# Low parts of the second weights subtracted on POOL, between its indirect transfers, in place of on DVE

## Chip, cores and metric

One Trainium2 (trn2) chip, one core of it. The metric is the device time of one execution in microseconds. All times come from runs on that chip or from the trace of one profiled execution of the kernel before.

## What is computed

Inputs are x (2 x 2048 x 512, float32) and a short context (2 x 77 x 512). The reference, cut to what matters here:

```python
x = x + cross_attention(layernorm(x), ctx)          # 16 heads, 77 keys
h = layernorm(x)
q = (h @ Wq)                                        # retrieval queries, 4 heads, two halves
sc, ix = top_k(q . keys, 8)                         # 64 keys a half
scores, pk = top_k(sums of both halves, 8)          # 32 experts a token out of 2048
w = silu(h . down_embed[idx]) * softmax(scores)
experts = sum(w * up_embed[idx])
mlp = silu(h @ Wg + bg) * (h @ Wu + bu) @ Wd + bd   # 512 -> 2048 -> 512
x = x + mlp + experts
```

The 4096 tokens go through both layers. The experts are not gathered: for each tile of tokens a dense table of 2048 experts x 512 tokens is made in DRAM with the softmax share of each chosen expert at its place and zero elsewhere, and the expert layer is then computed like a second MLP with 2048 hidden units, multiplied by this table.

## The kernel before, in words

Tokens go in 8 tiles of 512 (`NST`), each of four sub-tiles of 128. For each tile there are 32 blocks (`NB`) of 128 hidden units: 16 MLP blocks, then 16 expert blocks; 256 in all, in the order `ORDER`. Each float32 weight and activation is split into a high part (made by ACT as a rounded copy) and a low part (the difference), and a product takes three matmuls: high by high, high by low, low by high (`three`, lines 334 to 337).

A block n has segments, each of two halves: "first" (gate sums), for MLP blocks also "second" (up sums), and "project". In the slot "project" of block n PE does the projection of block n-2. So an MLP block has six half-segments or places, an expert block four. `STEPS` (made by `interleave`, which spends costs and credits at trace time) says for each place what other work stands there on every engine: pieces of the next tile's attention, of its retrieval (top-k, on DVE), and the scatters. It is the same list for all engines, and each engine walks it in order.

The weights of a block come in two parts. SyncE fills `stage1` and `stage2` (three buffers each) by DMA. ACT makes the high parts, at place 1 that of the second weights of block n-1 (`split_second`, line 1079). DVE makes the low part of the same at place 2 (`split_second`, lines 908 to 911), which counts up `second_low`. Two waits hang on that semaphore: PE's before the projection, and SyncE's before it fills the staging buffer again (`fill2`, line 381), behind which SyncE's other transfers stand in its queue.

```python
            def project(n, half):
                i, nb_ = n // NB, n % NB
                if half == 0:
                    pe.wait_ge(hidden_low, n + 1)
                    pe.wait_ge(second_low, n + 1)
```

ACT and DVE are held in turn by PE: line 1096's high part of the hidden values of block n waits for the projection of block n-2.

POOL (GpSimd) does two things in the main loop. In `flip_rows` (line 1155) it adds a bias row to a sub-tile of x. In `scatter` (line 1163) it starts one indirect DMA that writes 128 shares of one expert choice to the table; there are 32 for each sub-tile, 128 for each tile, 1024 in all. `interleave` puts two of them at a place when more than eight are waiting and one otherwise. The first of a sub-tile waits for the retrieval on DVE (`retrieved`), and the first of a tile for the table to be cleared. Before, nothing in POOL's queue was waited for by a block's projection: only SyncE's loads of the table for the tile's first expert blocks (`fill_weights`) wait for the scatters, and DVE for the row additions.

Of the kernel before, what the change touches and what calls it, by code (L numbers as in the profile page):

```python
# [25 lines left out]
STAGES = 3  # L26
# [3 lines left out]
BLOCKS = NST * NB  # L30
# [16 lines left out]
def attention_pieces(i):  # L47

    out = [("load", i)]
    if i and i % (NST // B) == 0:  # L50
        out += [("keys", i), ("vals", i)]
    out += [("stats", i, 0, t) for t in range(TT)]
    out += [("root", i, 0), ("wq", i, 0)] + [("centre", i, 0, t) for t in range(TT)] + [("wq", i, 1)]
    out += [("flip", i, 0, t) for t in range(TT)]
    out.append(("pause", i))
    out += [("q", i, g) for g in range(KD)]
    soft = []
    for t in range(TT):
        for g in range(KD):
            out.append(("score", i, t, g))  # L60
            if g == 1 and soft:
                out.append(soft.pop())
        soft.append(("soft", i, t))
    out += [soft.pop(), ("pause", i), ("turn", i, 0)]
    done, wo = 0, [("wo", i, k) for k in range(KD)]
    for m, (c, _) in enumerate(PAIRS):
        if c + 1 < NC and c == done:
            done = c + 1
            out.append(("turn", i, done))
        out.append(("pv", i, m))  # L70
        if done == NC - 1 and len(wo) > 1:
            out.append(wo.pop(0))
    out += wo
    out += [("out", i, t) for t in range(TT)]
    out += [("root", i, 1), ("w2", i, 0), ("centre", i, 1, 0), ("centre", i, 1, 1), ("w2", i, 1), ("centre", i, 1, 2),
            ("flip", i, 1, 0), ("centre", i, 1, 3), ("flip", i, 1, 1), ("w2", i, 2), ("flip", i, 1, 2), ("w2", i, 3),
            ("flip", i, 1, 3), ("pause", i)]
    out += [("sim", i, t) for t in range(TT)]
    return out
# [65 lines left out]
STEPS = interleave()  # L145
# [13 lines left out]
def program(nc, x, ctxT, wqT, wkT, wvT, woT, rqT_in, keyT_in, columns, abv, abo, bd, mlp, exp, out):  # L159
    f32, f32r, bf16, u32 = mybir.dt.float32, mybir.dt.float32r, mybir.dt.bfloat16, mybir.dt.uint32  # L160
    ALU, ACT, AX = mybir.AluOpType, mybir.ActivationFunctionType, mybir.AxisListType

    stack = ExitStack()
    with stack:
        def sb(name, shape, dt=f32):
            return stack.enter_context(nc.sbuf_tensor(name, shape, dt))

        def sem(name):
            return stack.enter_context(nc.semaphore(name))

        def f(ap):
            return ap.bitcast(f32)
# [22 lines left out]
        first_low, second_low, plane_low, keys_low, vals_low = (  # L195
            sem("first_low"), sem("second_low"), sem("plane_low"), sem("keys_low"), sem("vals_low"))
# [3 lines left out]
        first_high, second_high, plane_high, kv_high = (  # L200
            sem("first_high"), sem("second_high"), sem("plane_high"), sem("kv_high"))
# [68 lines left out]
        stage2 = [sb(f"stage2_{i}", [P, D]) for i in range(STAGES)]  # L270
        first = [(sb(f"first{i}H", [P, 2 * D], f32r), sb(f"first{i}L", [P, 2 * D], f32r)) for i in range(2)]
        second = [(sb(f"second{i}H", [P, D], f32r), sb(f"second{i}L", [P, D], f32r)) for i in range(2)]
# [47 lines left out]
        for h in range(NH):  # L320
            r = h * S
            while r < (h + 1) * S:
                c = r // P
                n = min((h + 1) * S, (c + 1) * P) - r
# [350 lines left out]
        def vector_program(v):  # L675
# [229 lines left out]
                    v.tensor_tensor(lo[:, 0:o], stage1[n % STAGES][:, 0:o], f(hi[:, 0:o]),  # L905
                                    ALU.subtract).then_inc(first_low, 1)

            def split_second(n):
                hi, lo = second[n % 2]
                v.wait_ge(second_high, n + 1)  # L910
                v.tensor_tensor(lo[:, :], stage2[n % STAGES][:, :], f(hi[:, :]), ALU.subtract).then_inc(second_low, 1)  # L911

            def hide(n):
                m, (kind, j) = n % 2, ORDER[n]
                v.wait_ge(gated, n + 1)
                if kind == MLP:
                    s = sums_before(n) + 1
                    v.wait_ge(summed, s + 1)
                    v.scalar_tensor_tensor(gate[m][:, :], bank[4 + s % 2][:, :], bu_c[j], gate[m][:, :],  # L919
                                           ALU.add, ALU.mult).then_inc(hidden, 1)  # L920
                else:
                    q_ = EXPERTS.index(n)
                    v.wait_ge(weights_in[q_ % ROOMS], 16 * (q_ // ROOMS + 1))
                    v.tensor_tensor(gate[m][:, :], dense[q_ % ROOMS][:, :], gate[m][:, :], ALU.mult).then_inc(hidden, 1)  # L924

            def split_hidden(n):
                hi, lo = hid[n % 2]
                v.wait_ge(hidden_high, n + 1)
                v.tensor_tensor(lo[:, :], gate[n % 2][:, :], f(hi[:, :]), ALU.subtract).then_inc(hidden_low, 1)  # L929
# [28 lines left out]
            for n in range(BLOCKS):  # L958
                for place_, (part_, half, todo) in enumerate(STEPS[n]):
                    if place_ == 0:  # L960
                        if n % NB == 2 and n > NB:
                            finish(n // NB - 1)
                        if n:
                            split_hidden(n - 1)
                    elif place_ == 1:
                        split_first(n + 1)
                    elif place_ == 2 and n:
                        split_second(n - 1)
                    if (part_, half) == ("project", 0):
                        hide(n)  # L970
                    beside(todo)
            split_hidden(BLOCKS - 1)
            split_second(BLOCKS - 1)
            finish(NST - 1)

        def scalar_program(a):
# [153 lines left out]
        def pool_program(g_):  # L1130
            g_.memset(ident[:, :], 0.0).then_inc(consts_made, 1)
            g_.wait_ge(consts_made, 1)
            g_.affine_select(out=ident[:, :], in_=ident[:, :], compare_op=ALU.not_equal, fill=1.0, base=0,
                             pattern=[[-1, P]], channel_multiplier=1).then_inc(consts_made, 1)
            g_.memset(kbd[0][:, :], 0.0).then_inc(consts_made, 1)
            g_.memset(vexp[0][:, :], 0.0).then_inc(consts_made, 1)
            g_.memset(kblk[:, :, :], 0.0).then_inc(consts_made, 1)
            g_.memset(kbd[1][:, :], 0.0).then_inc(consts_made, 1)
            g_.memset(vexp[1][:, :], 0.0).then_inc(consts_made, 1)
            g_.memset(zero[:, :], 0.0).then_inc(consts_made, 1)  # L1140
            g_.iota(slot[:, :], pattern=[[1, TOP]], base=0, channel_multiplier=0,
                    allow_small_or_imprecise_dtypes=True).then_inc(consts_made, 1)
            g_.iota(token[:, :], pattern=[[P, TT]], base=0, channel_multiplier=1,
                    allow_small_or_imprecise_dtypes=True).then_inc(consts_made, 1)
            g_.iota(dump[:, :], pattern=[[ST, HT]], base=NEXP * ST, channel_multiplier=0,
                    allow_small_or_imprecise_dtypes=True).then_inc(consts_made, 1)
            g_.memset(earlier[:, :, :], 1.0).then_inc(consts_made, 1)
            g_.wait_ge(consts_made, 12)
            g_.affine_select(out=earlier[:, :, :], in_=earlier[:, :, :], compare_op=ALU.is_gt, fill=0.0, base=0,
                             pattern=[[1, HT], [-1, HT]], channel_multiplier=0).then_inc(consts_made, 1)  # L1150
            g_.wait_ge(consts_in, N_CONST)

            def flip_rows(i, half, t):
                g_.wait_ge(centred, (i * 2 + half) * TT + t + 1)
                g_.tensor_tensor(xt[i % 2][:, t, :], xt[i % 2][:, t, :], (bd_row if half else bo_row)[:, :],  # L1155
                                 ALU.add).then_inc(row_added, 1)

            def scatter(i, t, k):
                if t == 0 and k == 0:
                    g_.wait_ge(zeroed[i % 2], 64 * (i // 2 + 1))  # L1160
                if k == 0:
                    g_.wait_ge(retrieved, (i * TT + t + 1) * RET_STEPS)
                g_.indirect_dma_start(out=table[i], out_offset=bass.IndirectOffsetOnAxis(  # L1163
                    ap=place[i % 2][:, t, k:k + 1], axis=0), in_=share[i % 2][:, t, k:k + 1],
                    in_offset=None).then_inc(scattered[i % 2], 16)

            pieces_of = {"flip": flip_rows, "scatter": scatter}

            def beside(todo):
                for key in todo:  # L1170
                    if key[0] in pieces_of:
                        pieces_of[key[0]](*key[1:])

            beside(attention_pieces(0))
            for n in range(BLOCKS):
                for _, _, todo in STEPS[n]:
                    beside(todo)

        sync_program(nc.sync)
        tensor_program(nc.tensor)  # L1180
# [42 lines left out]
```

## Time and profile before

| | |
|---|---|
| median of 3 runs | 2627.7 us (2623.84 to 2633.07) |
| the profiled execution: its own time | 2618.63 us |
| the profiled execution: span of the trace | 2617.0 us |
| instructions | 31235 |
| mean granted TensorE clock | 0.963 |

The span runs from the first to the last instruction in the trace; the execution's own time is 1.6 us more. PE is TensorE's matmuls, PEld its weight loads, SPq SyncE's DMA queue. A line number is that of the kernel before. "Idle before" is time that an engine stood still just before an instruction, with what released it. Where "issue" is named, nothing that the trace shows released it.

### The profile page before, as it was taken

To read this page: it belongs to the slowest core of one execution; us is meant where nothing else is said; L and a number is where in the kernel's file an instruction comes from. 1 tells how busy PE (TensorE), PEld (TensorE's weight loads), DVE (VectorE), ACT (ScalarE), POOL (GpSimd) and SP (SyncE) were. 2 spreads that over 40 slices of the span, in tenths; PEclk is the share of its full clock that TensorE was granted. 3 is DMA by queue.
4 is the path that set the end of the run, shared out by engine and by line. 5 is a ranking of instruction groups with operands and counts; after the bars stand their busy time and mean duration, and the time that the engine had idled before them with its cause. 6 is when DMAs were issued, how large, how long until landed. Compare 5 with 4: busy or idle time off the path is not lost.

```text
span 2617.0 us, 31235 instructions
## 1 busy us (share of the span) xinstructions
PE 2342.6 (90%) x10216; PEld 1876.6 (72%) x10216; DVE 1684.4 (64%) x3784; ACT 1204.5 (46%) x2588; POOL 1221.1 (47%) x1105
## 2 busy tenths in 40 slices
PE   5677889998999989979899888998899978999989
PEld 4455767876787767857778666786678756787867
DVE  4569546975578555965559754695557945678434
ACT  2434643556444653536445473453734436444323
POOL 2017851576227741576205762177612774127720
PEclk9789999999999999999999999999999989999999
DMA  3315533574347543664337864387634985349843
GB/s 134 134 38 105 100 93 102 118 139 88 109 117 135 107 91 109 139 128 107 89 109 136 125 87 103 103 131 118 107 111 107 125 110 89 113 107 123 110 104 106
DMA packets 159999, 288.18 MB, mean 110 GB/s; under 512 B 48734, under 2 KB 48734, under 8 KB 156254
## 3 DMA queue, kind: packets, MB, share of 16 engines
q1 hardware_dynamic: 127070, 285.60, 52.3%
q0 software_dynamic: 32768, 0.59, 1.1%
q8 instruction: 82, 1.34, 0.3%
q14 instruction: 79, 0.65, 0.2%
HBM read 240.76 MB, written 45.00 MB: 109 GB/s over the span
## 4 chain that ended last, share of the span: by engine, by line
PE 36%; DVE 26%; POOL 13%; issue 9%; ACT 9%; DMA 7%; SPq 1%; ACTq 0%; DVEq 0%; POOLq 0%
POOL routing L1163 13%; PE bank L335 12%; PE bank L337 11%; PE bank L336 11%; DMA out<-xt 2%; ACT plain L1034 2%; DVE first0L L905 2%; DVE gate L924 2%; DVE first1L L905 2%; DMA plane<-in_wqT 2%; PE bank L332 2%; DVE second0L L911 1%; DVE hid1L L929 1%; DVE second1L L911 1%; DVE same L854 1%
## 5 line engine op out<-in xcount | busy, mean ns | idle before, releaser
L1163 POOL DMA_INDIRECT routing<-share,place x1024 | 1118.4, 1092 | 755.4 <-issue 377.3
L335 PE MATMUL bank<-zT,first0H 128*128 128x512 f32 x768 | 316.2, 412 | 58.7 <-DVE first0L L905 54.8
L335 PE MATMUL bank<-zT,first1H 128*128 128x512 f32 x768 | 309.6, 403 | 28.1 <-DVE gate L919 21.4
L336 PE MATMUL bank<-zT,first0H 128*128 128x512 f32 x768 | 310.1, 404 | 0.0
L337 PE MATMUL bank<-zT,first0L 128*128 128x512 f32 x768 | 309.8, 403 | 0.0
L337 PE MATMUL bank<-zT,first1L 128*128 128x512 f32 x768 | 304.7, 397 | 0.0
L336 PE MATMUL bank<-zT,first1H 128*128 128x512 f32 x768 | 304.5, 396 | 0.0
L1155 POOL TENSOR_TENSOR xt<-xt,bd_row 128x512 f32<-128x512 f32 x32 | 51.8, 1622 | 531.8 <-DVE zn L697 515.6
L1096 ACT ACTIVATE hid0H<-gate 128x512 fp32r<-128x512 f32 x128 | 81.0, 633 | 383.6 <-PE bank L337 155.4
L1096 ACT ACTIVATE hid1H<-gate 128x512 fp32r<-128x512 f32 x128 | 80.9, 632 | 323.7 <-PE bank L337 175.9
L335 PEld LDWEIGHTS bank<-zT,first0H 128*128 128x128 f32 x768 | 150.0, 195 | 95.7 <-issue 59.8
L335 PE MATMUL bank<-second1H,hid1H 128*128 128x512 f32 x512 | 202.3, 395 | 0.0
L335 PE MATMUL bank<-second0H,hid0H 128*128 128x512 f32 x512 | 202.1, 395 | 0.0
L336 PE MATMUL bank<-second1L,hid1H 128*128 128x512 f32 x512 | 200.7, 392 | 0.0
L337 PE MATMUL bank<-second1H,hid1L 128*128 128x512 f32 x512 | 200.4, 391 | 0.0
L336 PE MATMUL bank<-second0L,hid0H 128*128 128x512 f32 x512 | 199.9, 390 | 0.0
L337 PE MATMUL bank<-second0H,hid0L 128*128 128x512 f32 x512 | 199.8, 390 | 0.0
L335 PEld LDWEIGHTS bank<-zT,first1H 128*128 128x128 f32 x768 | 146.2, 190 | 66.7 <-DVE gate L919 25.7
L929 DVE TENSOR_TENSOR hid1L<-gate,hid1H 128x512 fp32r<-128x512 f32 x128 | 92.1, 719 | 148.1 <-ACT hid1H L1096 148.1
L337 PEld LDWEIGHTS bank<-zT,first0L 128*128 128x128 f32 x768 | 149.6, 195 | 35.0
L336 PEld LDWEIGHTS bank<-zT,first0H 128*128 128x128 f32 x768 | 150.1, 196 | 29.7
L337 PEld LDWEIGHTS bank<-zT,first1L 128*128 128x128 f32 x768 | 146.1, 190 | 33.8
(157 smaller groups left out, 5046.5 us busy)
## 6 DMA issues: line engine op xcount, KB each, us to landing
stage<-in_mlp SPq DMA_DIRECT2D x128, 512.0 KB, 7.7
stage<-in_experts SPq DMA_DIRECT2D x256, 256.0 KB, 2.9
routing<-zero SPq DMA_DIRECT2D x32, 1024.0 KB, 8.9
stage<-in_mlp SPq DMA_DIRECT2D x128, 256.0 KB, 8.0
dense<-routing SPq DMA_DIRECT2D x128, 256.0 KB, 3.5
routing<-share,place POOLq DMA_INDIRECT x1024
xt<-in_x SPq DMA_DIRECT2D x32, 256.0 KB, 7.9
plane<-in_wqT SPq DMA_DIRECT2D x8, 1024.0 KB, 12.0
```

The lines of the kernel that those rows point to most:

```text
L332: return pe.transpose(bank[b][0:cols, col:col + rows], src, ident[0:rows, 0:rows])
L335: pe.matmul(o, lH, rH, start=start, stop=False)
L336: pe.matmul(o, lH, rL, start=False, stop=False)
L337: return pe.matmul(o, lL, rH, start=False, stop=stop)
L905: v.tensor_tensor(lo[:, 0:o], stage1[n % STAGES][:, 0:o], f(hi[:, 0:o]), ALU.subtract).then_inc(first_low, 1)
L911: v.tensor_tensor(lo[:, :], stage2[n % STAGES][:, :], f(hi[:, :]), ALU.subtract).then_inc(second_low, 1)
L924: v.tensor_tensor(gate[m][:, :], dense[q_ % ROOMS][:, :], gate[m][:, :], ALU.mult).then_inc(hidden, 1)
L929: v.tensor_tensor(lo[:, :], gate[n % 2][:, :], f(hi[:, :]), ALU.subtract).then_inc(hidden_low, 1)
L1034: last = a.activation(probs_of(i, t)[:, h * S:(h + 1) * S], bank[6 + g_ % 2][:, c:c + S], ACT.Exp, bias=guard[:, h:h + 1], scale=E ** -0.5 ...
L1096: a.activation(hid[n % 2][0][:, :], gate[n % 2][:, :], ACT.Copy).then_inc(hidden_high, 1)
L1155: g_.tensor_tensor(xt[i % 2][:, t, :], xt[i % 2][:, t, :], (bd_row if half else bo_row)[:, :], ALU.add).then_inc(row_added, 1)
L1163: g_.indirect_dma_start(out=table[i], out_offset=bass.IndirectOffsetOnAxis(ap=place[i % 2][:, t, k:k + 1], axis=0), in_=share[i % 2][:, t, ...
```

## The change

The subtraction moves from DVE's program to POOL's, with the same operands, the same wait for ACT's high part and the same semaphore. It stands at the same place 2 in the order, ahead of the scatters and row additions of that place and behind those of all places before. Nothing else is changed. The full diff:

```diff
@@ -905,11 +905,6 @@
-            def split_second(n):
-                hi, lo = second[n % 2]
-                v.wait_ge(second_high, n + 1)
-                v.tensor_tensor(lo[:, :], stage2[n % STAGES][:, :], f(hi[:, :]), ALU.subtract).then_inc(second_low, 1)
-
@@ -964,13 +959,10 @@
                     elif place_ == 1:
                         split_first(n + 1)
-                    elif place_ == 2 and n:
-                        split_second(n - 1)
                     if (part_, half) == ("project", 0):
                         hide(n)
                     beside(todo)
             split_hidden(BLOCKS - 1)
-            split_second(BLOCKS - 1)
             finish(NST - 1)
@@ -1171,10 +1163,18 @@
+            def split_second(n):
+                hi, lo = second[n % 2]
+                g_.wait_ge(second_high, n + 1)
+                g_.tensor_tensor(lo[:, :], stage2[n % STAGES][:, :], f(hi[:, :]), ALU.subtract).then_inc(second_low, 1)
+
             beside(attention_pieces(0))
             for n in range(BLOCKS):
-                for _, _, todo in STEPS[n]:
+                for place_, (_, _, todo) in enumerate(STEPS[n]):
+                    if place_ == 2 and n:
+                        split_second(n - 1)
                     beside(todo)
+            split_second(BLOCKS - 1)
```

POOL's queue before, from the end of tile 0's scatters (`x40`) over tile 1's (`x107` and the next) to the row additions of tile 2's second norm. The names are `routing`, the table in DRAM, `xt`, the tokens, and `bo_row`, `bd_row`, the bias rows:

```order
L1163 DMA routing<-share,place 1064960x1 x40
L1155 TENSOR_TENSOR xt<-xt,bd_row 128x512 x4
L1163 DMA routing<-share,place 1064960x1 x107
L1155 TENSOR_TENSOR xt<-xt,bo_row 128x512
L1163 DMA routing<-share,place 1064960x1 x2
L1155 TENSOR_TENSOR xt<-xt,bo_row 128x512
L1163 DMA routing<-share,place 1064960x1 x2
L1155 TENSOR_TENSOR xt<-xt,bo_row 128x512
```

POOL's queue in the changed kernel, at the start of tile 1's scatters (lines 1155 and 1147 there are 1163 and 1155 of before, line 1169 is the moved subtraction):

```order
L1155 DMA routing<-share,place 1064960x1 x2
L1169 TENSOR_TENSOR second0L<-stage_2,second0H 128x512
L1155 DMA routing<-share,place 1064960x1 x8
L1169 TENSOR_TENSOR second1L<-stage_0,second1H 128x512
L1155 DMA routing<-share,place 1064960x1 x8
L1169 TENSOR_TENSOR second0L<-stage_1,second0H 128x512
L1155 DMA routing<-share,place 1064960x1 x7
L1169 TENSOR_TENSOR second1L<-stage_2,second1H 128x512
L1155 DMA routing<-share,place 1064960x1 x4
L1169 TENSOR_TENSOR second0L<-stage_0,second0H 128x512
L1155 DMA routing<-share,place 1064960x1 x7
L1169 TENSOR_TENSOR second1L<-stage_1,second1H 128x512
```

One subtraction now stands behind every 4 to 8 scatters there, and behind 12 in the MLP blocks that follow, where 107 scatters stood in one row. PE's order is the same in both kernels; on DVE 256 subtractions are gone from between the pieces of the retrieval and the attention. POOL's queue near the end of tile 0's scatters in the changed kernel:

```order
L1169 TENSOR_TENSOR second1L<-stage_0,second1H 128x512
L1155 DMA routing<-share,place 1064960x1 x12
L1169 TENSOR_TENSOR second0L<-stage_1,second0H 128x512
L1155 DMA routing<-share,place 1064960x1 x6
L1169 TENSOR_TENSOR second1L<-stage_2,second1H 128x512
L1155 DMA routing<-share,place 1064960x1 x2
L1169 TENSOR_TENSOR second0L<-stage_0,second0H 128x512
L1169 TENSOR_TENSOR second1L<-stage_1,second1H 128x512
```

The last blocks of a tile's scatters hold 6 and 2 of them instead of 12; after that the subtractions follow one another.

## Rows read from the trace of the kernel before

**Rows 1.** The page, part 1: busy time of each engine, share of the span.
```profile
PE 2342.6 (90%) x10216; PEld 1876.6 (72%) x10216; DVE 1684.4 (64%) x3784; ACT 1204.5 (46%) x2588; POOL 1221.1 (47%) x1105
```

**Rows 2.** The page, part 2: POOL's busy tenths in 40 equal slices of 65 us.
```profile
POOL 2017851576227741576205762177612774127720
```

**Rows 3.** The page, part 4: the chain that ended last, by line.
```profile
POOL routing L1163 13%; PE bank L335 12%; PE bank L337 11%; PE bank L336 11%; DMA out<-xt 2%; ACT plain L1034 2%; DVE first0L L905 2%; DVE gate L924 2%; DVE first1L L905 2%; DMA plane<-in_wqT 2%; PE bank L332 2%; DVE second0L L911 1%; DVE hid1L L929 1%; DVE second1L L911 1%; DVE same L854 1%
```

**Rows 4.** Waits of POOL: engine, line, releaser: total us, times, longest us.
```profile
POOL routing L1163 <- issue: 377.3, 1012, 12.7
POOL routing L1163 <- DVE place L873: 376.8, 8, 48.7
```

**Rows 5.** Timeline of POOL among tile 1's scatters: start us, duration us, instruction.
```profile
621.73 0.96 POOL L1163 DMA_INDIRECT routing<-share,place  x1 [0.30 <-issue]
622.71 1.30 POOL L1155 TENSOR_TENSOR xt<-xt,bo_row 128x512 f32<-128x512 f32 x1
624.18 0.99 POOL L1163 DMA_INDIRECT routing<-share,place  x1 [0.17 <-issue]
```

**Rows 6.** Timeline of DVE: the centring that the addition at 622.71 waits for.
```profile
552.96 1.03 DVE L697 TENSOR_SCALAR zn<-xt,mv,rstd 128x512 f32<-128x512 f32 x2
```

**Rows 7.** Windows over eight tiles' scatters (L1163, x128 each): sum of us, busy.
```profile
sum 1524.00, POOL 1117.31; mean POOL 139.66
```

**Rows 8.** Windows from each tile's first scatter, L911 alone: us, DVE busy (count), clock.
```profile
189.00:335.00 146.00, 8.17 (x12) 0.95 0.51 95
475.00:604.00 129.00, 9.64 (x15) 0.99 0.61 119
764.00:867.00 103.00, 10.10 (x15) 0.98 0.80 142
1068.00:1195.00 127.00, 10.40 (x16) 0.95 0.68 133
1394.00:1509.00 115.00, 10.17 (x15) 0.96 0.84 127
1705.00:1823.00 118.00, 10.88 (x16) 0.99 0.85 131
2010.00:2143.00 133.00, 10.88 (x16) 0.95 0.85 116
2333.00:2437.00 104.00, 10.63 (x16) 1.00 0.92 127
```

**Rows 9.** Timeline of DVE: the last subtraction in two of those windows, tiles 1 and 5.
```profile
603.26 0.69 DVE L911 TENSOR_TENSOR second0L<-stage,second0H 128x512 fp32r<-128x512 f32 x1
...
1822.11 0.69 DVE L911 TENSOR_TENSOR second0L<-stage,second0H 128x512 fp32r<-128x512 f32 x1
```

**Rows 10.** Timeline of PE: the first matmul that uses each of them.
```profile
621.38 0.39 PE L335 MATMUL bank<-second0H,hid0H 128*128 128x512 f32 x1
...
1849.16 0.40 PE L335 MATMUL bank<-second0H,hid0H 128*128 128x512 f32 x1
```

**Rows 11.** Windows on L1163 alone: dense DVE work (tile 2), light DVE work (tile 7).
```profile
764.00:866.00 102.00, 80.26 (x72) 0.98 0.79 143
...
2428.00:2520.00 92.00, 63.78 (x62) 1.00 0.64 78
```

**Rows 12.** Window on PE where tile 7's first expert block waits: PE busy, granted clock.
```profile
2509.00:2529.00 20.00, 9.46 (x41) 0.82 0.31 95
```

**Rows 13.** Timeline of PE at tile 0's first expert block, after a wait.
```profile
388.08 0.77 PE L335 MATMUL bank<-zT,wide 128*128 128x512 f32 x1 [9.61 <-DVE zT L716]
388.65 0.63 PE L336 MATMUL bank<-zT,wide 128*128 128x512 f32 x1
389.08 0.63 PE L337 MATMUL bank<-zT,wide 128*128 128x512 f32 x1
```

**Rows 14.** The longest-groups view of DVE, the moved subtraction: busy us, mean ns.
```profile
L911 DVE TENSOR_TENSOR second1L<-stage,second1H 128x512 fp32r<-128x512 f32 x128 | 92.3, 721 | 6.1 <-ACT second1H L1079 6.1
L911 DVE TENSOR_TENSOR second0L<-stage,second0H 128x512 fp32r<-128x512 f32 x128 | 88.7, 693 | 15.0 <-ACT second0H L1079 15.0
```

## The prediction

> **What bounds the kernel now.** I read the busy shares first, then the slices, the chain, POOL's waits, and then the timelines around the scatters. PE is busy for 90% of the span and POOL for 47% [rows 1]: by that view POOL has room for 256 small operations. The slices say otherwise. POOL is at 5 to 8 tenths in three slices of about every five and near empty in the others [rows 2]: its work comes in eight bursts, one for each tile's 128 scatters. The line of the waits to look at is the one on `place`: over 1024 scatters, in 32 groups that each wait for their retrieval, POOL was released by DVE only 8 times [rows 4]. So each burst, once begun, is behind everything that it could wait for until its end. The timeline gives the distance. POOL's row addition that needs the centring of 552.96 us [rows 6] starts at 622.71, directly behind a scatter [rows 5]. POOL is 69 us late there. That costs nothing before, since no projection waits for POOL, and the table is loaded later. Scatters have 13% of the chain that ended last, 340 us [rows 3], about what two bursts of 190 us take; in order of time the chain has them in tiles 0 and 7, whose first expert blocks wait for them.
>
> **The change part by part.**
>
> *Removed from DVE:* 256 subtractions, 92.3 + 88.7 = 181 us busy [rows 14]. On the path that sets the end they have 1% + 1% of 2617 us, 52 us [rows 3]. Half of the blocks will turn out to be paced by POOL, where this gains nothing, so I take 25 us off. From both sides: 0 and 52.
>
> *Added to POOL:* 256 subtractions of the same shape. The row addition is the same instruction class and shape and stands among scatters. A scatter takes 0.96 us and the idle time before it is 0.30 us, 1.26 us from one to the next; with an addition between them it is 624.18 - 621.73 = 2.45 us [rows 5]. So one costs 2.45 - 1.26 = 1.19 us of queue.
>
> *The wait that matters:* PE's projection of block m now needs POOL to have passed its place 2 of block m+1. POOL in a burst has fallen behind. A block with 8 scatters takes POOL 8 x 1.42 + 1.19 = 12.5 us, an MLP block with 12 takes 18.2 us (the 1.42 from 102 us for 72 scatters [rows 11]). DVE passes the same blocks at 103 us for 15 of them, 6.9 us each, in tile 2, and 6.5 us in tile 7 [rows 8]. PE's cushion is what lies between DVE's subtraction and PE's first use of it: 621.38 - 603.26 = 18.1 us in tile 1, 1849.16 - 1822.11 = 27.0 us in tile 5 [rows 9, 10]. It is used up in two or three blocks, and from there PE goes at POOL's pace until the tile's scatters are through.
>
> The sum for the bursts:
>
> 1. POOL's own time: the eight windows from a tile's first to its last scatter are 1524 us in sum, 190 each [rows 7]. They hold the row additions and the pauses of POOL too. The subtractions ahead of each last scatter are the 121 of rows 8 less one a tile, 113, by 1.19 us: 134 us. Together 1658 us.
> 2. The time that the same blocks take now: 146 + 129 + 103 + 127 + 115 + 118 + 133 + 104 = 975 us [rows 8].
> 3. The cushion, once per burst: 18 and 27 us as above, less at the end of the last tile, where blocks are short. I take 21, 168 us in all.
> 4. 1658 - 975 - 168 = 515 us.
> 5. The last blocks of a burst hold 6 and 2 scatters (the order shows it), 6 x 1.42 + 1.19 = 9.7 us of POOL or less, while they take PE more than that. So POOL is furthest behind one to three blocks before the window's end, and what it catches up after that is no gain, since PE has lost it. I take 12 us a tile, 96 us; from both sides 0 and 20 us a tile.
> 6. What tiles 0 and 7 wait for the scatters now goes away, since their expert blocks come several blocks after a later end of the burst: 9.6 us in tile 0 [rows 13], and about 20 - 9.5 = 10.5 us in tile 7 [rows 12]. That is -20 us.
> 7. Scatters go faster where DVE is quieter: 1.42 us against (92 - 8)/62 = 1.35 us, with one pause of about 8 us taken out [rows 11]; such pauses are up to 12.7 us long [rows 4]. In the stretched bursts DVE has about half its present share. I take 1.38, 1024 x 0.04 = 41 us off. From both sides 0 and, at the 1.26 us of rows 5, 1024 x 0.16 = 164 us.
>
> Sum: 515 + 96 - 20 - 41 - 25 = 525 us. The profiled execution took 2618.6 us, which makes 3144 us; I say 3140. It lies 9 us under the median of the runs, well within the uncertainty of the sum.
>
> *Moved past other queues:* on SyncE the refill of `stage2` waits for POOL now, with the refills of `stage1`, the table's loads and clearings and the next tile's x behind it. It asks for the subtraction three blocks back, and a block lasts 12 us or more there, so I cost it at nothing. If that cover were gone, each load would be late by a few microseconds in a block that PE waits in anyway. ACT and DVE are held by PE as before. The wait for `second_high` that POOL gets costs nothing in a burst, where ACT is far ahead. Outside the bursts it stops POOL while nothing else stands there.
>
> **A rule weighed.** Additions on POOL took 1.30 us in rows 5; the moved subtraction took DVE 0.69 us [rows 9]. The Trainium skill (SBUF: State Buffer, "SBUF: two separate sides") says that GpSimd and VectorE share one pair of ports under an exclusive lock, which a VectorE operation with two SBUF inputs also takes against a GpSimd operation that reads SBUF. By that rule, each subtraction on POOL could first sit out one on DVE.
>
> **The rivals.**
>
> - *Contention of the two elementwise engines.* If each POOL subtraction sits out one DVE operation of 0.69 us [rows 9], 113 x 0.69 = 78 us are added in the bursts: 3222 us. For it: DVE's mean of 721 ns beside 0.69. Against: the addition in rows 5, at full DVE load, took 1.30.
> - *Quick scatters.* With DVE quiet all go at 1.26 us, item 7 at its far end: 3144 - 123 = 3021 us. Against it: in the quiet stretch of tile 7 they still took 1.35.
> - *A cold PE.* In a burst PE works about half the time. After a wait of 9.61 us its matmuls start 0.43 us apart [rows 13], the lower of the two clocks, where rows 12 grant 0.82 over a stretch that is half idle. If the burst's blocks all ran at that pace, the 36 matmuls of an MLP block would take 15.5 us, still under POOL's 18.2, but those with attention pieces beside would not be hidden: some 5 a tile by 5 us, 200 us, 3340 us. The Trainium skill (TensorE: Matmul & The Clock Gate, "What's actually happening") has the throttled state as the default that activity releases.
> - *Faster, POOL's idle half takes it in.* The subtractions slip in between the scatters and PE's cushion covers them, DVE loses its 52 us of the chain [rows 3]: 2567 us. It decides itself at one point: POOL must be less than the cushion of 18 to 27 us behind. Rows 5 and 6 show 69 us without the added work. Only if the engine started the subtractions past queued scatters could it be; the addition at 622.71 does not.
> - *The change has no effect on the order* and the time stays: the order of POOL's queue shows the subtractions between the scatters, so I leave almost nothing for this.
>
> **How the numbers follow.** Forecast 0.68; contention 0.10; quick scatters 0.10; cold PE 0.08; faster 0.03; no effect 0.01. The predicted time is that of the likeliest case, 3140 us. Its own bounds are 20 us a tile at most in item 5 (+64), none of it (-96), none of item 7 (+41) and 0 or 52 for DVE. Not all fall on one side; with quick scatters at one end and contention at the other I give 3020 to 3260. About 0.3% (8 us) can be told from no change here. Slower 0.96, within it 0.01, faster 0.03.
>
> **What would show it.** Right: PE gets long waits on POOL's new line, 50 to 90 us a tile, all in the stretches with scatters; POOL's busy time rises by about 256 x 1.3 = 333 us to some 1550; each burst is as long as before plus 15 to 20 us, though it spans the same blocks; between bursts the pace of the blocks stays. DVE's busy time falls by about 181 us. Tile 7's wait for the table is gone. Wrong: PE's waits on POOL of under 20 us a tile; or POOL's operations at 2 us; or blocks in the bursts longer than POOL's work in them, with PE's clock low.

## The result and the profile after

| | before | changed |
|---|---|---|
| median of 4 runs | 2625.77 us | 3194.62 us |
| lowest to highest | 2617.4 to 2633.07 | 3187.47 to 3203.91 |
| profiled execution, its own time | 2618.63 us | 3195.31 us |

The ratio is 1.2187, with an interval of 1.2146 to 1.2229: the change costs 22%. Between the two profiled executions it is 576.7 us; 525 were forecast.

The page of the changed kernel, parts 1, 2 and 4, answering to [rows 1 to 3] (line 1155 is now the scatter, line 1169 the moved subtraction):

```profile
PE 2508.0 (79%) x10216; PEld 1983.6 (62%) x10216; DVE 1673.7 (52%) x3528; ACT 1207.3 (38%) x2588; POOL 1546.8 (48%) x1361
...
POOL 1058625871387414873148732586125871258622
PEclk9788898889988999879998899887998879988799
...
POOL routing L1155 31%; PE bank L335 11%; PE bank L337 10%; PE bank L336 10%; POOL second0L L1169 2%; POOL second1L L1169 2%; ACT plain L1026 2%; PE bank L332 1%; DVE first0L L905 1%; DVE gate L919 1%; DVE first1L L905 1%; DVE wide L721 1%; ACT first1H L1065 1%; ACT L1026 1%; DVE zT L703 1%
```

POOL's busy share is hardly higher, 48% after 47%, and yet scatters now have 31% of the chain that ended last, where they had 13%. The busy share of an engine over the whole span does not tell what this change costs. DVE's busy time fell by 10.7 us only, though 181 us of work left it; the experiments come back to that.

PE's waits, the longest in total (us, times, longest):

```profile
PE bank L335 <- POOL second0L L1169: 225.8, 45, 19.1
PE bank L335 <- POOL second1L L1169: 215.6, 44, 7.4
PE bank L335 <- ACT plain L1026: 56.0, 43, 4.0
PE bank L335 <- issue: 55.4, 7, 9.0
```

Before, the first line of this view was ACT's:

```profile
PE bank L335 <- ACT plain L1034: 54.8, 38, 4.0
```

The first two of the changed kernel are new, 441 us together; ACT's is as before. The 7 under "issue" stand before the first projection of each of tiles 1 to 7. Each of them ends 0.10 us after the end of POOL's subtraction for that block, as the lines below show for tile 7, so these 55 us count with POOL's: 497 us in all, 48 to 74 us a burst, and none outside the bursts.

One MLP block in tile 7's burst shows how the pace is set. POOL in the changed kernel:

```profile
2916.81 1.31 POOL L1169 TENSOR_TENSOR second1L<-stage,second1H 128x512 fp32r<-128x512 f32 x1
2918.28 1.78 POOL L1155 DMA_INDIRECT routing<-share,place  x1 [0.17 <-issue]
...
2934.71 0.96 POOL L1155 DMA_INDIRECT routing<-share,place  x1 [0.30 <-issue]
2935.70 1.28 POOL L1169 TENSOR_TENSOR second0L<-stage,second0H 128x512 fp32r<-128x512 f32 x1
```

From one subtraction to the next, with the twelve scatters between, it is 2935.70 - 2916.81 = 18.9 us, and there is no idle time but the 0.17 and 0.30 us at each start. PE, held first by the subtraction that ends at 2936.98 us and then by the next two:

```profile
2937.07 0.77 PE L335 MATMUL bank<-second0H,hid0H 128*128 128x512 f32 x1 [8.96 <-issue]
...
2953.45 0.76 PE L335 MATMUL bank<-second1H,hid1H 128*128 128x512 f32 x1 [6.17 <-POOL second1L L1169]
2954.01 0.63 PE L336 MATMUL bank<-second1L,hid1H 128*128 128x512 f32 x1
2954.44 0.63 PE L337 MATMUL bank<-second1H,hid1L 128*128 128x512 f32 x1
...
2958.37 0.40 PE L335 MATMUL bank<-zT,first0H 128*128 128x512 f32 x1
2958.60 0.40 PE L336 MATMUL bank<-zT,first0H 128*128 128x512 f32 x1
...
2970.05 0.77 PE L335 MATMUL bank<-second0H,hid0H 128*128 128x512 f32 x1 [6.04 <-POOL second0L L1169]
```

PE waits 6.17 us, does a block, and waits 6.04 us again: a block every 16.6 us, where its own work is 8.2. (POOL's scatters are a little quicker in these two blocks than in the one above, so the pace is 16.6 us and not 18.9.) After each wait the matmuls start 0.43 us apart, the lower clock, for about 4.5 us, and then 0.23. This costs nothing as long as PE waits for POOL again in the next block, since that wait is only so much shorter, and POOL itself is not held by PE in a burst: its 114 subtractions there have 2.5 us of idle time before them in all. PE's 165 us of added busy time are in these slower matmuls; the six groups of the projection have 190 us more than before, the others a little less.

The windows over the eight bursts, the scatters alone (tile 7's and the sum, to [rows 7]), and ahead of them tile 7's in the kernel before:

```profile
2332.00:2519.00 187.00, 139.00 (x128) 1.00 0.79 102
...
2824.00:3030.00 206.00, 134.76 (x128) 0.80 0.49 64
sum 1624.00, POOL 1082.91; mean POOL 135.36
```

The granted clock is 0.80 where it was 1.00 before; over all eight it is 0.80 to 0.86 where it was 0.95 to 1.00. Each window is rounded outward to whole microseconds; from the first scatter's start to the last one's end they are 1618 us in sum, with 114 subtractions in them.

That the loss lies in the bursts alone is seen from the first matmul of a projection, here blocks 182, 198 and 208, ahead of, behind and well behind tile 6's scatters. Before:

```profile
2008.89 0.39 PE L335 MATMUL bank<-second0H,hid0H 128*128 128x512 f32 x1
...
2167.34 0.40 PE L335 MATMUL bank<-second0H,hid0H 128*128 128x512 f32 x1
...
2286.52 0.48 PE L335 MATMUL bank<-second0H,hid0H 128*128 128x512 f32 x1
```

And in the changed kernel:

```profile
2427.31 0.39 PE L335 MATMUL bank<-second0H,hid0H 128*128 128x512 f32 x1
...
2657.26 0.39 PE L335 MATMUL bank<-second0H,hid0H 128*128 128x512 f32 x1
...
2774.42 0.48 PE L335 MATMUL bank<-second0H,hid0H 128*128 128x512 f32 x1
```

It is late by 418.4, 489.9 and 487.9 us: 71.5 us are lost in the burst, and in the ten blocks behind it nothing is lost and 2 us are won. Read so, the eight bursts lose 48, 70, 82, 73, 69, 89, 72 and 98 us, 601 in all. Tiles 0 and 7 get 10.1 and 12.5 us back at their first expert blocks, whose table is there in time now. What is left over between the bursts is about 2 us, won and not lost.

### The profile page after: what moved, and what is told of

It reads as the page before. It is cut to its first block, busy times and chain, and to the rows that moved or that the text cites. A ratio compares the mean times of both kernels' runs of the same rounds, so it can differ in the third digit from the quotient of the medians.

```text
span 3193.7 us, 31235 instructions
## 1 busy us (share of the span) xinstructions
PE 2508.0 (79%) x10216; PEld 1983.6 (62%) x10216; DVE 1673.7 (52%) x3528; ACT 1207.3 (38%) x2588; POOL 1546.8 (48%) x1361
## 4 chain that ended last, share of the span: by engine, by line
POOL 36%; PE 33%; issue 14%; DVE 11%; ACT 6%; DMA 0%; SPq 0%; ACTq 0%; DVEq 0%; POOLq 0%
POOL routing L1155 31%; PE bank L335 11%; PE bank L337 10%; PE bank L336 10%; POOL second0L L1169 2%; POOL second1L L1169 2%; ACT plain L1026 2%; PE bank L332 1%; DVE first0L L905 1%; DVE gate L919 1%; DVE first1L L905 1%; DVE wide L721 1%; ACT first1H L1065 1%; ACT L1026 1%; DVE zT L703 1%
## 5 line engine op out<-in xcount | busy, mean ns | idle before, releaser
L1155 POOL DMA_INDIRECT routing<-share,place x1024 | 1083.2, 1058 | 413.6 <-issue 358.2
L335 PE MATMUL bank<-second0H,hid0H 128*128 128x512 f32 x512 | 238.8, 466 | 281.2 <-POOL second0L L1169 225.8
L1169 POOL TENSOR_TENSOR second1L<-stage,second1H 128x512 fp32r<-128x512 f32 x128 | 181.2, 1416 | 574.7 <-ACT second1H L1071 573.3
L1169 POOL TENSOR_TENSOR second0L<-stage,second0H 128x512 fp32r<-128x512 f32 x128 | 179.3, 1400 | 515.9 <-ACT second0H L1071 514.6
L335 PE MATMUL bank<-second1H,hid1H 128*128 128x512 f32 x512 | 239.9, 469 | 215.8 <-POOL second1L L1169 215.6
L335 PEld LDWEIGHTS bank<-second0H,hid0H 128*128 128x128 f32 x512 | 114.2, 223 | 323.9 <-issue 300.7
L335 PEld LDWEIGHTS bank<-second1H,hid1H 128*128 128x128 f32 x512 | 115.0, 225 | 258.5 <-issue 234.1
L924 DVE TENSOR_TENSOR hid0L<-gate,hid0H 128x512 fp32r<-128x512 f32 x128 | 97.6, 763 | 281.1 <-ACT hid0H L1088 280.5
L336 PE MATMUL bank<-second1L,hid1H 128*128 128x512 f32 x512 | 231.5, 452 | 0.0
L335 PEld LDWEIGHTS bank<-zT,first0H 128*128 128x128 f32 x768 | 150.5, 196 | 51.1 <-issue 20.2
```

The costliest lines, as they stand in the source:

```text
L335: pe.matmul(o, lH, rH, start=start, stop=False)
L336: pe.matmul(o, lH, rL, start=False, stop=False)
L1169: g_.tensor_tensor(lo[:, :], stage2[n % STAGES][:, :], f(hi[:, :]), ALU.subtract).then_inc(second_low, 1)
```

## The experiments

Where a ratio is given it is against the kernel before on the same chip. That kernel's medians there were 2612 to 2646 us, so ratios are compared and not times.

**The wait alone.** DVE makes the low parts as before; POOL only sets a mark.

```diff
+            def pass_second(n):
+                g_.wait_ge(second_high, n + 1)
+                g_.memset(mark[:, n:n + 1], 0.0).then_inc(passed, 1)
...
                     pe.wait_ge(second_low, n + 1)
+                    pe.wait_ge(passed, n + 1)
```

> DVE makes the low parts as in the kernel before. POOL only writes one column (128x1) at the same place of its queue, after the same wait for ACT's high part, and PE's projection waits for that mark too. Theory of the queue (PE is held at the pace at which POOL gets through its scatters; what the moved operation itself takes is small): the loss stays except for the 113 operations in the bursts by about 1.1 us, 125 of 577 us, so 3060 to 3100 us, and PE waits for POOL 30 to 60 us a tile. Rival (the loss is the operation on POOL, 1.41 us instead of 0.71, and its contention with DVE): nearly all of the loss goes, 2620 to 2680 us.

It took 3038.48 us in its single run, beside a median of 2646.27 us for the kernel before on that chip: a ratio of 1.148, where the whole change has 1.219. Its span is 3036.8 us, 420 above the 2617.0 us of the kernel before, which was profiled on another chip. PE's longest wait:

```profile
PE bank L337 <- POOL mark L1179: 405.5, 91, 14.9
```

So about two thirds of the loss by the ratios, and nearly three quarters by the spans, come with an operation that does next to no work. It is the place in the queue behind the scatters. The eight bursts are 1487 us long here and 1618 us in the changed kernel. These 131 us are about what the 114 real subtractions in them take: 147.9 us, where the marks take 13.4. They are most of the 577 - 420 = 157 us between the two spans. The run came in under the expected range, which was a miss; its scatters took 1053 ns on average, where they had 1092 before. SyncE's refill of `stage2` waits for DVE alone in this run, as before. So its wait for POOL, DVE's longer operations and the difference of the chips have 157 - 131 = 26 us between them by the spans, and some 55 by the ratios.

**The work alone.** POOL subtracts two bias rows into a spare tile at the same places; nobody waits for it.

```diff
+                        g_.tensor_tensor(spare[:, :], bo_row[:, :], bd_row[:, :], ALU.subtract).then_inc(passed, 1)
```

> The kernel before, with POOL doing 255 subtractions of the same shape at the same places, of two bias rows into a tile that nobody reads; DVE still makes the low parts, and nobody waits for POOL's operations. Theory of the queue: only tiles 0 and 7, whose first expert block waits for the last scatter, get longer, by 12 and 15 operations of 1.19 us, 32 us together: 2645 to 2665 us. Rival (operation and contention are the loss): 2900 us or more.

The ratio is 1.0387 (1.0344 to 1.0431), some 102 us. That is a miss: 32 were expected. It is far from the rival's loss, but about 70 us come from something that the queue doesn't explain. Against the trace of before PE slips here by 14 to 25 us in every tile, and DVE's operations got longer. DVE's groups in this run, one that reads its two inputs from SBUF and one with an input in PSUM:

```profile
L921 DVE SCALAR_TENSOR_TENSOR gate<-bank,bias_col,gate 128x512 f32<-128x512 f32 x128 | 95.6, 747 | 81.0 <-PE bank L339 77.9 <-ACT gate L1090 1.6 <-issue 0.2
L907 DVE TENSOR_TENSOR first0L<-stage,first0H 128x1024 fp32r<-128x1024 f32 x64 | 91.5, 1430 | 17.9 <-ACT first0H L1075 17.8
```

Before, the first was 747 ns too, the second 1260. DVE's own second low parts [rows 14] went from 721 and 693 ns to 878 and 830. Taken one by one, 60 of these 256 overlap in time with a subtraction or a row addition on POOL and took 1423 ns on average; the other 196 took 680. Of the operations on line 921, with an input in PSUM, 13 overlap with one and took 748 ns, the other 115 took 746.

**A write alone.** The same, but POOL fills the tile with a constant, and so reads nothing from SBUF.

```diff
-                        g_.tensor_tensor(spare[:, :], bo_row[:, :], bd_row[:, :], ALU.subtract).then_inc(passed, 1)
+                        g_.memset(spare[:, :], 0.0).then_inc(passed, 1)
```

> As the run with the work alone, but POOL fills the 128x512 tile with a constant instead of subtracting two rows: it reads nothing from SBUF (0.52 us by the trace of before). In the run with the work alone DVE's operations with two SBUF inputs got longer (first low part 1260 to 1430 ns, second low part 721 to 878 ns) and those that read PSUM did not (747 and 747 ns). Theory of contention for the port: with nothing read on POOL DVE's means stay at those of before (within 20 ns), and only the 12 and 15 operations ahead of tiles 0 and 7's tables are left, 0.2 to 0.6 us each: 2618 to 2640 us by the profiled run, ratio 1.000 to 1.008. Rival (any second operation on POOL delays its scatters or DVE): ratio 1.02 or more.

The ratio is 1.0031 (1.0000 to 1.0062). The lines of POOL's fill and DVE's two groups:

```profile
L1183 POOL MEMSET spare<- 128x512 f32 x255 | 137.2, 538 | 704.0 <-ACT second1H L1081 372.6 <-ACT second0H L1081 326.3
```

```profile
L921 DVE SCALAR_TENSOR_TENSOR gate<-bank,bias_col,gate 128x512 f32<-128x512 f32 x128 | 95.6, 747 | 87.6 <-PE bank L339 84.5 <-ACT gate L1090 1.6 <-issue 0.2
L907 DVE TENSOR_TENSOR first0L<-stage,first0H 128x1024 fp32r<-128x1024 f32 x64 | 80.6, 1259 | 16.7 <-ACT first0H L1075 16.7
```

The first low part is back at 1259 ns; the second ones have 726 and 728 ns, the second of which is 35 above before, a little outside what was expected. The operation is also shorter, 0.54 us instead of 1.42, so the loss in time can't be put to the reads by this run alone. The stretch of DVE's operations can. In both runs POOL has 255 added operations; 40 of DVE's second low parts overlap with a fill here and took 684 ns on average, where those beside an operation that reads took 1423. So only operations on POOL that read SBUF stretch DVE's, and only those of DVE that read both inputs from SBUF. This agrees with the rule of the Trainium skill (SBUF: State Buffer, "SBUF: two separate sides") on which the rival of contention stood.

**Few scatters, without and with the change.**

```diff
             def scatter(i, t, k):
+                if k:
+                    return
```

> The kernel before with one scatter of each 32 left out of none but the first: only k = 0 of each sub-tile is scattered, 4 a tile instead of 128, so most expert shares are missing from the output. It is the base for the next run. All theories: 15 to 25 us below the kernel before, since the waits of tiles 0 and 7 for their table (9.6 and 10.5 us) go: 2595 to 2610 us.

> The changed kernel with the same 4 scatters a tile instead of 128 (most expert shares are missing from the output). Theory of the queue: no burst, no loss; the 256 subtractions on POOL cost nothing, and DVE's relief shows by itself, 0 to 50 us: 2560 to 2610 us, at or under the run with few scatters before. Rival (operation, contention, the way through a second engine): still 200 us or more above that run, 2800 us.

Without the change the ratio is 0.9658 (0.9630 to 0.9685), with it 0.9728 (0.9699 to 0.9756). The first is a miss: the scatters cost the kernel before 88 us and not 20. The second answers the question: with no bursts the change costs 0.7%, 19 us by the medians, instead of 22%. Its sign is a miss all the same, since a small gain was expected. DVE's groups in the two, first without the change:

```profile
L919 DVE SCALAR_TENSOR_TENSOR gate<-bank,bias_col,gate 128x512 f32<-128x512 f32 x128 | 95.6, 747 | 86.7 <-PE bank L337 84.0 <-ACT gate L1088 1.4 <-issue 0.2
L905 DVE TENSOR_TENSOR first0L<-stage,first0H 128x1024 fp32r<-128x1024 f32 x64 | 77.8, 1215 | 16.7 <-ACT first0H L1073 16.7
```

and with it:

```profile
L905 DVE TENSOR_TENSOR first0L<-stage,first0H 128x1024 fp32r<-128x1024 f32 x64 | 107.6, 1681 | 18.2 <-ACT first0H L1065 18.2
L914 DVE SCALAR_TENSOR_TENSOR gate<-bank,bias_col,gate 128x512 f32<-128x512 f32 x128 | 95.7, 748 | 95.0 <-PE bank L337 87.8 <-ACT gate L1080 5.6 <-issue 0.2
```

The low part of the first weights, which PE waits for, takes 1681 ns instead of 1215. With the other half's, there are 128 operations of this size in the run with the change: the 92 that overlap with a subtraction or a row addition on POOL took 1664 ns on average, the other 36 took 1213. The one with an input in PSUM stays at 748.

**The relief alone.** DVE subtracts 8 of 512 columns; POOL gets nothing.

```diff
-                v.tensor_tensor(lo[:, :], stage2[n % STAGES][:, :], f(hi[:, :]), ALU.subtract).then_inc(second_low, 1)
+                v.tensor_tensor(lo[:, 0:8], stage2[n % STAGES][:, 0:8], f(hi[:, 0:8]), ALU.subtract).then_inc(second_low, 1)
```

> The kernel before with DVE's subtraction cut to 8 of 512 columns, nothing added to POOL; the other columns of the second low parts are zero, so that product is left out of the output though PE still does it. It is the relief without its price. If DVE's operations lie on the path as the chain said: up to 52 us less, ratio 0.980 to 0.990. If DVE's share there is always replaced by another wait: ratio 0.995 to 1.000.

The ratio is 0.9862 (0.9811 to 0.9913), 36 us. The relief is real and within the 0 to 52 us of the prediction. The change collects next to nothing of it. In the bursts POOL sets the pace, and elsewhere what DVE no longer does it loses again in longer operations: of the 181 us taken off its busy time 170 came back.

**Which of the subtractions cost.** A rule puts a block's subtraction on POOL when no scatter stands in its own block, the next or the eight before, 63 of 256, and in the second run the other way round. PE and SyncE wait for both engines' counts.

```diff
+    quiet = not any(scatters(m) for m in range(max(0, n - 8), n + 2))
...
-                    pe.wait_ge(second_low, n + 1)
+                    pe.wait_ge(second_low, lows(n, False))
+                    pe.wait_ge(pool_low, lows(n, True))
```

> Only the 63 subtractions are moved to POOL that have no scatter in their own block, the next one or the eight before; the other 193 stay on DVE, and PE and SyncE wait for each engine's count. Theory of the queue: no loss, since POOL has nothing before these operations: ratio 0.99 to 1.01. If the second engine's contention or its longer operation held PE by itself, 63 of 256 would give a quarter of the loss, ratio 1.05.

> The complement: the 193 subtractions in and just behind the bursts go to POOL, the 63 quiet ones stay on DVE. Theory of the queue: the whole loss is here, 3160 to 3210 us. Rival (every moved operation costs the same): three quarters of it, about 3050 us.

The quiet 63 give 1.0052 (1.0023 to 1.0081), the other 193 took 3166.9 us in a single run, beside a median of 2612.31 on that chip, 555 us more. Nearly all of the loss is with the second set: 2.9 us for each of its operations, against 0.2 us for each of the quiet ones (12 us in all by the medians).

**The same scatters, less dense.**

```diff
-                due = 2 if len(waiting) > 8 else 1
+                due = 2 if len(waiting) > 8 and i == 0 else 1
```

> The kernel before with the same scatters spread: from tile 1's first MLP block on one scatter a place instead of two, so 4 in an expert block and 6 in an MLP block, and the 11 to 15 left at once in the second block before they are needed. Base for the next run. Nobody waits for POOL but the first expert blocks: ratio 0.99 to 1.01.

> The changed kernel with the scatters spread in the same way. Theory of the queue: POOL needs 4 x 1.4 + 1.2 = 6.8 us for an expert block that takes PE 5.5, and 9.7 for an MLP block that takes 8.2 to 18, so PE's cushion of 18 us and more covers most; tile 0, whose scatters are as before, keeps its 38 us and tile 1's start about 10; with 20 us that the run with few scatters showed as the price of the moved work itself, 50 to 80 us above the run before this, 2680 to 2720 us. Rival (the number of scatters or the moved operation sets the loss, not how dense they stand): 3100 us or more.

The ratios are 1.0010 (0.9988 to 1.0031) and 1.0631 (1.0599 to 1.0664). Spreading the scatters changes nothing without the change and takes its loss from 569 to 162 us by the medians, with the same 1024 scatters and the same 256 subtractions. The size was a miss, 50 to 80 us having been expected. PE's waits on POOL in this run:

```profile
PE bank L335 <- POOL second1L L1169: 80.9, 39, 18.3
PE bank L335 <- POOL second0L L1169: 67.3, 35, 9.0
```

Of these 148 us, 64 are in the blocks of tile 0, where the scatters stand as before, 8 to 11 in each of tiles 1 to 6, and 30 in tile 7. Two waits of tile 7, one block apart:

```profile
2583.43 0.47 PE L335 MATMUL bank<-second1H,hid1H 128*128 128x512 f32 x1 [1.05 <-POOL second1L L1169]
...
2592.89 0.47 PE L335 MATMUL bank<-second0H,hid0H 128*128 128x512 f32 x1 [1.05 <-POOL second0L L1169]
```

POOL needs 9.46 us for an MLP block with six scatters and a subtraction, PE's own work there is 8.16 us, and the difference is lost in each block once the cushion is gone. The expectation had these two numbers nearly right and let the cushion cover them. Tiles 0 and 7 win back 22 us at their tables, which leaves about 162 - 148 + 22 = 36 us that are no waits on POOL. DVE's longer operations may be in them; that was not tried apart.

## Why the prediction was right, and by what its parts were off

The direction and the mechanism were as forecast, and 3194.62 us lies inside the range: 576.7 us were lost for 525 forecast. One term, DVE's relief, was wrong in kind, and two others were off in size. Against each item of the sum:

- *POOL's own time in the bursts* (items 1 and 7), 1658 - 41 = 1617 us: measured 1618. In the changed kernel it is 1.36 us on average from one scatter to the next and 2.56 us with a subtraction between them, so a subtraction costs 1.20 us of queue. The 1.19 us, taken from a single row addition [rows 5], was right, and so were the slightly quicker scatters, whose mean went from 1092 to 1058 ns.
- *What the same blocks took before* (items 2, 3 and 5), 975 + 168 - 96 = 1047 us: measured 1618 - 601 = 1017. Item 3, the cushion at the last subtraction of each of the windows of rows 8, is 173 us in the trace of the kernel before, for 168. So item 5 is left with 975 + 173 - 1017 = 131 us for 96, 16 us a tile where 12 were taken, still within its 0 to 20. Item 5 was sized as what POOL catches up before the window's end; by the last block of each burst that waited for POOL that is about 105 of the 131 us. The rest is no catching up: the bursts start some 10 us later against the blocks, and PE slips about 15 us more behind those blocks.
- *The waits of tiles 0 and 7* (item 6), -20 us: measured -22.6.
- *DVE's relief*, -25 us: measured about -2. This is the one step that failed in kind. The prediction expected DVE's busy time to fall by 181 us; it fell by 10.7. The relief alone is worth 36 us, and DVE's longer operations take back what the bursts leave of it. The prediction had weighed the lock on the ports only as something that POOL would suffer in a burst, where rows 5 spoke against it. It is DVE that pays, outside the bursts as well.
- *SyncE's queue* was costed at nothing. SyncE waited 1509 us for POOL's subtractions, where it had waited 312 us for DVE's, and DVE waited 114 us for the next tile's x instead of 53. Yet neither PE nor ACT nor DVE waited for a load of weights to the blocks in either trace. No run tries this term alone; by the run with the wait alone it can be no more than a part of 26 to 55 us.

Of the 52 us by which the loss was larger, item 5 has about 35, the relief 23 and POOL's own time 1, while items 3 and 6 take off 5 and 3.

Of the rivals, *faster* and *no effect* are out by the result. *Quick scatters* did not come: 134.76 us for 128 of them, with DVE 44% busy in tile 7's burst, is 1.05 us each and not 0.96. *A cold PE* was right in its first half, a granted clock of 0.80 in the burst, and wrong in its price: the cold matmuls lie in time that PE would else wait for POOL. *Contention* as priced, on POOL's side in the bursts, did not show: the 114 subtractions there took 1.30 us on average, as the row additions did before. The 142 outside the bursts took 1.50, and no projection waited for them.

Of the signs named for being right, most came: PE's waits on POOL are 48 to 74 us a burst for the 50 to 90 named; POOL's busy time rose to 1546.8 us for some 1550; between the bursts the pace stayed; tile 7's wait is gone. Two did not. DVE's busy time did not fall by 181 us. And the bursts are 8 to 19 us longer, 12 on average, where 15 to 20 were named; the prediction's own sum, 134 - 41 = 93 us over eight bursts, gives the 12.

## What to carry to other kernels

An engine at 47% busy can have no room at all: look for whether it ever waits for its inputs within a stretch, and how late its operations run after what they depend on (69 us here), before you put something in its queue that the busiest engine waits for. What counts is the engine's work per block beside the block's time, and how many blocks of cushion the consumer has; a cushion of two or three blocks covers a peak and never a rate that lasts. And work moved from DVE to POOL need not relieve DVE: here both engines' operations read their inputs from SBUF, and with 181 us moved away DVE's busy time fell by 10.7.

## What the runs showed of the hardware that I had not expected

- DVE's subtraction with both inputs in SBUF (128x1024) takes 1213 ns on average alone and 1664 ns where it overlaps with a subtraction or an addition on POOL; the one with an input in PSUM keeps its 747 to 748 ns, and a POOL operation that only writes leaves both as they are.
- The 992 scatters left out cost the kernel before 88 us, though hardly a block waits for them by name. The chain of [rows 3] has 56 of its 335 us of scatters in tiles 2, 4, 5 and 6, which the prediction passed over when it put them in tiles 0 and 7. Where the rest beyond the 20 us of tiles 0 and 7 goes was not tried.
- POOL pauses once after the 113th scatter of every tile, the same place in every 128, for 5.4 to 12.7 us before and 3.7 to 14.0 us in the changed kernel; the trace names no releaser for it. In the changed kernel PE is held by it: its longest wait on POOL ends behind the longest of these pauses.

```profile
3006.86 0.95 POOL L1155 DMA_INDIRECT routing<-share,place  x1 [13.95 <-issue]
...
3016.83 0.77 PE L335 MATMUL bank<-second0H,hid0H 128*128 128x512 f32 x1 [19.08 <-POOL second0L L1169]
```
